# A sort between two expert layers: where the overlap test, the tile tables and the first weight splits stand

## What was changed

The overlap test (with `e_hot`) becomes `expert_clashes`, and it, `tile_tables` and `tile_words` now come after the index list and the first gather's index column. `expert_bases` stands after the first seven slots of one-hots. Low parts 0 and 1 of expert 0 stand ahead of the wait for TensorE's counts, 2 and 3 ahead of the wait for the last place matmuls, 4 after the index column. TensorE's matmuls on `e_cmp` and `e_hot` move to match, and GpSimd, which read the tables after a wait for the index list alone, now waits for the tables too.

```diff
@@ -485,6 +485,7 @@
                 if t.i is not None or t.n >= 3:
                     add_rows(t.plus(-3), field(word, k))
 
+            pool.wait_ge(s_eready, 1)
             end = m_rounds(pool, m_step, t_words[:, 2])
             word = pool.value_load(t_words[0:1, 2, dyn(end.i + end.c // 4, 1)], min_val=0, max_val=2 ** 30 - 1)
             for back in (3, 2, 1):
@@ -744,10 +745,6 @@
 
             pe.wait_ge(s_ecol, 1)
             pe.matmul(pl[0:E, 0:1], before[0:E, 0:E], e_col[:, 2:3], start=True, stop=True).then_inc(s_ebase, 1)
-            pe.wait_ge(s_ecmp, 1)
-            pe.matmul(pl[:, 0:ML], ones[0:E, 0:P], e_cmp[:, :], start=True, stop=True).then_inc(s_eid, 1)
-            pe.wait_ge(s_ehot, 1)
-            pe.matmul(py[0][:, 0:ML], ones[0:E, 0:P], e_hot[:, :], start=True, stop=True).then_inc(s_eclash, 1)
 
 
             def place(sl, first=False, last=False):
@@ -759,6 +756,8 @@
                               stop=last and k == K - 1).then_inc(s_hotused, 1)
 
             slots_before(lambda sl: place(sl, first=sl.c == 0))
+            pe.wait_ge(s_ecmp, 1)
+            pe.matmul(pl[:, 0:ML], ones[0:E, 0:P], e_cmp[:, :], start=True, stop=True).then_inc(s_eid, 1)
             slot_groups(pe, place, 0, SORT_GROUPS - 1)
             for sl in range(XT - SORT_RING, XT):
                 place(At(None, sl), last=sl == XT - 1)
@@ -821,7 +820,10 @@
                 for _ in range(n):
                     pe.matmul(bank[4][:, :], id_b[:, :], wsp[:, 0, 0, 0:D], start=True, stop=True)
 
-            keep_busy(18)
+            keep_busy(12)
+            pe.wait_ge(s_ehot, 1)
+            pe.matmul(py[0][:, 0:ML], ones[0:E, 0:P], e_hot[:, :], start=True, stop=True).then_inc(s_eclash, 1)
+            keep_busy(6)
             pe.wait_ge(s_mready, 1)
             pe.wait_ge(s_eready, 1)
             transpose_h(At(None, 0))
@@ -1037,11 +1039,19 @@
             x_rounds(dve, step)
 
 
+            def split_low(e, n):
+                dve.wait_ge(s_whi, e * WPART + (n + 1))
+                at = slice(n * WP, (n + 1) * WP)
+                dve.tensor_tensor(wsp[:, dyn(e % SLOTS, 1), 1, at], wst[:, dyn(e % 2, 1), at], wsp[:, dyn(e % SLOTS, 1), 0, at],
+                                  ALU.subtract).then_inc(s_wlo, 1)
+
             s = s_ms
             done[0] = 0
             dve.wait_ge(s_mm, XT)
             dve.tensor_reduce(m_cnt[:, :], mm[:, :, :], AX, ALU.add).then_inc(s_mcnt, 1)
             alone(s, dve.tensor_tensor_scan(flat(m_run), ones[:, 0:E * XT], flat(mm), 0.0, ALU.mult, ALU.add))
+            for n in range(2):
+                split_low(0, n)
             dve.wait_ge(s_mcnt, 1)
             dve.wait_ge(s_msum, 1)
             offsets(s, pg[:, 0:E], pg[:, E:2 * E], m_tot, m_toti, m_off, m_run[:, :, XT - 1], m_cnt, E, 1)
@@ -1065,20 +1075,26 @@
             dve.tensor_scalar(e_col[:, 2:3], e_tiles[:, 0:1], 1.0, None, ALU.max).then_inc(s_ecol, 1)
 
 
-            for n in range(2):
-                ins = dve.tensor_scalar(e_from[:, n:n + 1], e_tiles[:, 1:2], float(P), -float((2 - n) * P), ALU.mult, ALU.add)
-            alone(s, ins)
-            for n in range(2):
-                alone(s, dve.scalar_tensor_tensor(e_seen[:, :], pg[0:E, P:2 * P], float((n + 1) * P - 1), ones[0:E, 0:P],
-                                                  ALU.is_le, ALU.mult, accum_out=e_span[:, 0, n:n + 1]))
-                alone(s, dve.scalar_tensor_tensor(e_seen[:, :], pg[0:E, 2 * P:3 * P], e_from[:, n:n + 1], ones[0:E, 0:P],
-                                                  ALU.is_le, ALU.mult, accum_out=e_span[:, 1, n:n + 1]))
-            alone(s, dve.tensor_tensor(e_over[:, :], e_span[:, 0], e_span[:, 1], ALU.is_ge))
-            alone(s, dve.tensor_tensor(e_clash[:, :], e_over[:, 0:1], e_over[:, 1:2], ALU.max))
-            dve.wait_ge(s_ebase, 1)
-            alone(s, dve.tensor_copy(e_col[:, 3:4], pl[0:E, 0:1]))
-            dve.tensor_scalar(e_cmp[:, :], iota_f[0:E, 0:ML], e_col[:, 3:4], None, ALU.is_ge).then_inc(s_ecmp, 1)
-            dve.tensor_scalar(e_hot[:, :], iota_f[0:E, 0:ML], e_col[:, 3:4], e_clash[:, 0:1], ALU.is_equal, ALU.mult).then_inc(s_ehot, 1)
+            def expert_bases():
+
+                dve.wait_ge(s_ebase, 1)
+                alone(s, dve.tensor_copy(e_col[:, 3:4], pl[0:E, 0:1]))
+                dve.tensor_scalar(e_cmp[:, :], iota_f[0:E, 0:ML], e_col[:, 3:4], None, ALU.is_ge).then_inc(s_ecmp, 1)
+
+            def expert_clashes():
+
+                for n in range(2):
+                    ins = dve.tensor_scalar(e_from[:, n:n + 1], e_tiles[:, 1:2], float(P), -float((2 - n) * P), ALU.mult, ALU.add)
+                alone(s, ins)
+                for n in range(2):
+                    alone(s, dve.scalar_tensor_tensor(e_seen[:, :], pg[0:E, P:2 * P], float((n + 1) * P - 1), ones[0:E, 0:P],
+                                                      ALU.is_le, ALU.mult, accum_out=e_span[:, 0, n:n + 1]))
+                    alone(s, dve.scalar_tensor_tensor(e_seen[:, :], pg[0:E, 2 * P:3 * P], e_from[:, n:n + 1], ones[0:E, 0:P],
+                                                      ALU.is_le, ALU.mult, accum_out=e_span[:, 1, n:n + 1]))
+                alone(s, dve.tensor_tensor(e_over[:, :], e_span[:, 0], e_span[:, 1], ALU.is_ge))
+                alone(s, dve.tensor_tensor(e_clash[:, :], e_over[:, 0:1], e_over[:, 1:2], ALU.max))
+                dve.tensor_scalar(e_hot[:, :], iota_f[0:E, 0:ML], e_col[:, 3:4], e_clash[:, 0:1], ALU.is_equal, ALU.mult).then_inc(s_ehot, 1)
+
             tiles = m_tot[0:1, 1, E - 1:E]
 
             def tile_tables():
@@ -1124,22 +1140,16 @@
                 dve.tensor_tensor(colh[:, r], grid(ML), of_slot(0, ML), ALU.is_equal).then_inc(s_hot, 1)
 
             slots_before(onehots)
-            slot_groups(dve, onehots, 0, SORT_HALF)
-            tile_tables()
-            tile_words()
-            slot_groups(dve, onehots, SORT_HALF, SORT_GROUPS)
+            expert_bases()
+            slot_groups(dve, onehots, 0, SORT_GROUPS)
+            for n in range(2, 4):
+                split_low(0, n)
             dve.wait_ge(s_hotused, XT * K)
 
             alone(s, unfilled(s, pu[0][:, 0:ML], m_fix, m_row[:, 0:ML], ML))
             dve.tensor_copy(g_i[:, :], m_row[:, 0:4]).then_inc(s_gi, 1)
             dve.sem_inc(s_mready, 1)
 
-
-            def split_low(e, n):
-                dve.wait_ge(s_whi, e * WPART + (n + 1))
-                at = slice(n * WP, (n + 1) * WP)
-                dve.tensor_tensor(wsp[:, dyn(e % SLOTS, 1), 1, at], wst[:, dyn(e % 2, 1), at], wsp[:, dyn(e % SLOTS, 1), 0, at],
-                                  ALU.subtract).then_inc(s_wlo, 1)
 
             def hT_out(t):
                 b = t.mod(2)
@@ -1191,8 +1201,10 @@
                 with dve.Else():
                     part(t, lambda c: None)
 
-            for n in range(WPART):
-                split_low(0, n)
+            split_low(0, 4)
+            expert_clashes()
+            tile_tables()
+            tile_words()
             dve.wait_ge(s_eready, 1)
             hT_out(At(None, 0))
             hT_out(At(None, 1))
```

## What the kernel has to compute

```python
x = x + tanh(g_xattn) * xattn(layernorm(x), token_ids, ctx)   # 4 experts, chosen by token id
x = x + tanh(g_ffn) * moe(layernorm(x))                        # 32 experts, the top 8 for each of 2048 tokens
# moe:
scores = softmax(x @ wg.T); weights, idx = top_k(scores, 8); weights /= weights.sum(-1)
order = argsort(idx.reshape(-1))                               # pairs of token and expert, by expert
xs = x[t_s]                                                    # 16384 rows of 512
h = silu(ragged_dot(xs, w1)) * ragged_dot(xs, v1)              # F = 192
out = zeros.at[t_s].add(ragged_dot(h, w2) * w_s[:, None])
```

## The kernel as it stood

| what | value |
|---|---|
| kernel time, median of 3 | 807.17 us (806.26 to 808.07) |
| the profiled execution | 809.66 us, span 807.9 us |
| TensorE busy | 734.3 us (91%) |
| VectorE busy | 560.6 us (69%) |
| 182 to 205 us: granted clock, TensorE busy | 0.50, 6.45 us of 23 |
| 205 to 235 us: granted clock, TensorE busy, VectorE busy | 0.73, 17.88 and 28.54 us of 30 |
| 235 to 246 us: granted clock, TensorE busy | 1.00, 7.47 us of 11 |
| 300 to 800 us: granted clock, TensorE busy | 0.99, 490.59 us of 500 |
| VectorE idle ahead of the totals (L881), for TensorE's counts | 1.13 us |
| VectorE idle ahead of the index list (L938), for the last place matmuls | 1.51 us |
| the eight place matmuls of a slot (L758), at 233.55 us | 0.73 us |
| first transposes of the second layer, start to the next matmul; the eight fillers (L822) behind them | 0.45 us; 1.89 us |
| first up-projection matmul of the second layer (L666) starts | 246.08 us |

### Its profile

One profiled execution on the slowest core, in us unless ns is written; L12 is line 12 of the kernel. 1 busy time (PEld: TensorE's weight loads), 2 busy tenths in 40 slices (PEclk: granted clock), 3 DMA queues, 4 the chain that ended last, 5 costly groups with the idle time before them and its releaser, 6 DMA issues.

```text
span 807.9 us, 24778 instructions
## 1 busy us (share of the span) xinstructions
PE 734.3 (91%) x5432; PEld 461.3 (57%) x5433; DVE 560.6 (69%) x1909; ACT 422.3 (52%) x983; POOL 529.0 (65%) x459
## 2 busy tenths in 40 slices
PE   4699999982568999999999999999999999999993
PEld 3446656652445666566666666666656666666661
DVE  7557888888976677666767666666677676666651
ACT  3467777752653555455545544545455465445431
POOL 2458888882014777766777676777667767767673
PEclk9699999995779999999999999999999999999996
DMA  7712332321018999999999999999999999998885
GB/s 268 247 52 81 120 108 93 120 95 68 1 26 243 210 222 203 258 228 209 214 243 247 216 210 201 239 226 244 212 212 213 245 234 220 206 256 164 144 152 77
DMA packets 85313, 145.96 MB, mean 181 GB/s; under 512 B 8960, under 2 KB 41728, under 8 KB 85280
## 3 DMA queue, kind: packets, MB, share of 16 engines
q0 software_dynamic: 38592, 98.25, 55.4%
q1 hardware_dynamic: 46688, 47.34, 18.7%
HBM read 94.32 MB, written 51.23 MB: 180 GB/s over the span
## 4 chain that ended last, share of the span: by engine, by line
PE 71%; DVE 12%; issue 5%; POOL 4%; DMA 3%; ACT 2%; SPq 1%; ACTq 1%; DVEq 1%; POOLq 0%
PE bank L666 39%; PE bank L772 8%; PE bank L803 4%; PE bank L808 4%; PE bank L807 4%; PE bank L805 4%; PE bank L804 4%; PE bank L793 3%; DVE st L958 2%; DMA table<-zero_row 1%; DVE CT L1122 1%; DVE CT L1124 1%; POOL rs L396 1%; DVE x1b L1002 1%; DMA out_rows<-x1b,x_to 1%
## 5 line engine op out<-in xcount | busy, mean ns | idle before, releaser
L474 POOL DMA_INDIRECT out_rows<-cstage,s_i x148 | 239.6, 1619 | 115.6 <-issue 57.7
L666 PE MATMUL bank<-wsp,xT 128*128 x1776 | 312.8, 326 | 1.7 <-DVE xT L1148 1.7
L666 PEld LDWEIGHTS bank<-wsp,xT 128*128 128x128 f16 x1776 | 168.0, 98 | 97.4 <-issue 2.0
L463 POOL DMA_INDIRECT xg<-table,g_i x152 | 152.8, 1005 | 98.9 <-DVE g_i L1134 44.4
L1177 DVE SCALAR_TENSOR_TENSOR th<-sil,gw,bank 128x192 f32<-128x192 f32 x148 | 60.9, 411 | 139.2 <-ACT sil L585 130.6
L1141 DVE TENSOR_TENSOR wsp<-wst,wsp (+1 forms) x160 | 101.6, 684 | 40.5 <-ACT wsp L568 39.0
L585 ACT ACTIVATE sil<-bank 128x192 f32<-128x192 f32 x148 | 48.8, 330 | 132.9 <-PE bank L666 132.6
L590 ACT ACTIVATE guhl<-th 128x192 bf16<-128x192 f32 x148 | 53.7, 363 | 112.9 <-DVE th L1177 112.8
L1148 DVE COPY xT<-bank 128x1024 f16<-128x1024 f16 x150 | 102.4, 682 | 4.5 <-PE bank L772 4.5
L575 ACT ACTIVATE cstage<-bank 128x512 f32<-128x512 f32 x148 | 87.3, 590 | 25.9 <-PE bank L808 25.7
L568 ACT ACTIVATE wsp<-wst (+1 forms) x160 | 92.8, 619 | 10.4 <-issue 7.7
(11 more groups left out here) (220 smaller groups left out, 1022.3 us busy)
## 6 DMA issues: line engine op xcount, KB each, us to landing
wst<-in_L_ffn_w SPq DMA_DIRECT2D x32, 384.0 KB
wst<-in_L_ffn_v SPq DMA_DIRECT2D x32, 384.0 KB
wst<-in_L_ffn_w SPq DMA_DIRECT2D x32, 256.0 KB
wst<-in_L_ffn_w SPq DMA_DIRECT2D x64, 128.0 KB
cstage<-in_ctx SPq DMA_DIRECT2D x4, 1024.0 KB, 6.9
xg<-table,g_i POOLq DMA_INDIRECT x152
out_rows<-cstage,s_i POOLq DMA_INDIRECT x148
table<-zero_row SPq DMA_DIRECT2D x4, 272.0 KB, 11.0
```

What stands on the lines that cost most here:

```text
L463: pool.indirect_dma_start(hrow_w[:, r], None, table, bass.IndirectOffsetOnAxis(ap=g_i[:, r:r + 1], axis=0))\
L474: pool.indirect_dma_start(out, bass.IndirectOffsetOnAxis(ap=s_i[:, r:r + 1], axis=0), ysb[:, r], None, compute_op=ALU.add).then_inc(s_add[ ...
L666: mm_ = pe.matmul(dst, lhs[:, (part * KD + k) * P:(part * KD + k + 1) * P], weights(w, k), start=first and k == 0 and (part, w) == (0, 0), ...
```

## Timing with the edit

The edit saved 0.53% of the run time.

The changed kernel takes 803.75 us (median of 7 runs, 800.76 to 804.82) where the kernel before takes 807.17 us (7 runs, 805.12 to 810.76). The ratio is 0.9947, 95% interval 0.9931 to 0.9963: 0.53% faster, or about 4.3 us, interval 3.0 to 5.6.

A forecast was written before the change was run, and what follows sets the result against it. The prediction took VectorE's chain of waits to bound the sort and TensorE the rest: 6.3 us won less 1.4 given back makes 4.9 net, somewhat less for semaphore hops, hence 802.6 us, range 800.9 to 805.2.

The forecast's parts named there:

- the main term: On VectorE in the sort: work moved out ahead of the index column makes that column ready 6.3 us earlier.
- The smaller term: Behind the index column: tables ready at 243.5 delay TensorE's second transposes from 244.37 to 245.8, giving 1.4 us back.
- The index column comes 6.3 us sooner.: In the sort on VectorE: 2.68 plus 4.24 us removed, less 0.45 for base and compare and 0.2 for low parts.
- Of that, 1.4 us is given back at the second transposes, since the first ones wait for the tables.: Behind the index column: tables at 243.5, then first transposes 0.45 and fillers 1.89, put second transposes at 245.8, not 244.37.
- The gathers are covered by the longer wait.: Behind the index column: the longer wait for the tables hides the gathers, so they add no loss to the sum.
- its rival: Loop entry: TensorE at half clock loses 3.2 us, third expert's weights delay gathers 3 us; about 808.9 us; slower 0.04.
- The clock holds, with idle stretches of 1.4 and 2.1 us.: On TensorE: new idle stretches of some 1.4 and 2.1 us, near the harmless 1.72 us, leave the granted clock unchanged.
- What is won up to the first up-projection is kept to the end, as TensorE bounds the loop.: Behind the sort: TensorE bounds the kernel, so the gain up to the first up-projection should reach the end whole.

## Afterwards

### Why the prediction was right

The prediction was 802.6 us, range 800.9 to 805.2, faster with a chance of 0.88. Measured were 803.75 us and 4.3 us less by the ratio (3.0 to 5.6), where 4.9 had been forecast before semaphore hops. The direction and the main term were right by their mechanism. The smaller term, what is given back behind the index column, came near its number by luck: another path gave it back.

**Main cause.** The change works by putting VectorE's work under time in which VectorE used to wait. The overlap test and the tile tables, 2.4 and 4.0 us of short instructions, now run while the first gathers are in flight, and four of the five low parts, 2.5 us, in two waits of the sort. The index column that starts the gathers is written 41.3 us behind the start of the mask count instead of 47.4, 6.1 us sooner. Of this, 1.0 us is given back because the second gather now lands 8.9 us behind that column instead of 7.9: the third expert's weight load, which the low parts release, goes out together with the gathers. The first up-projection starts 1.76 us behind that landing in both kernels, and so 5.1 us sooner (57.1 to 52.0). Neither half of the change does it alone. With the low parts put back behind the index column the kernel took 806.2 us, ratio 0.9990 to the kernel before, since the tables were then done 2.0 us later. With the low parts moved alone, tables and test left in place, it took 809.65 us, ratio 1.0040.

Point by point:

- *The index column comes 6.3 us sooner.* It came 6.1 us sooner in one trace of the changed kernel and 6.45 in the other. Between the two stands the place matmul group of the last slot, which in the first ran at half clock for a part (1.06 us after 0.73).
- *Of that, 1.4 us is given back at the second transposes, since the first ones wait for the tables.* The times came as forecast: the tables were done 7.0 us behind the index column, and the second transposes moved from 7.98 to 9.37 us behind it. But the first up-projection does not hang on them. In six of eight traces it started 1.75 to 1.76 us behind the landing of the second gather, while its distance from the second transposes was 0.99 to 1.71 us. Two runs show it. With TensorE's wait for the tables moved behind the transposes, the first transposes started 0.9 us sooner relative to the column, and the up-projection only 0.2. With the overlap test alone put back, the column came 1.61 us later, the tables at the same time, and the up-projection 1.63 us later. By the tables alone it could have started at 51.1 us instead of 52.0 (an estimate from the kernel with the low parts put back, in which it followed the tables by 2.86 us).
- *The gathers are covered by the longer wait.* This step failed: the sum put the delay of the gathers at nothing, and it is the whole of what was given back. With the low parts done sooner, the third expert's weights are requested 0.1 us ahead of the first gather. With the low parts moved alone the first transposes started 6.4 us behind the index column instead of 4.8, and with that load held back, 4.6; the second gather landed at 9.1 instead of 7.9, and 6.0 with the load held. The prediction had this delay in its rival alone, as an estimate of 3 us; it was 1.5 us for the first gather in the changed kernel (6.2 after 4.7) and 1.0 us for the second. The Trainium skill, "DMA: Bandwidth & Descriptors", section "Issuing engines are not separate DMA queues", says that DMAs from different engines run on the same 16 DMA engines and interleave. The traces agree: a gather issued by GpSimd came 1.6 us later once a load issued by SyncE went out with it.
- *The clock holds, with idle stretches of 1.4 and 2.1 us.* It held in one of two traces. The idle stretch ahead of the transposes was 2.0 us in both, but the fillers behind it ran at full clock in one (1.89 us for eight) and in part at half clock in the other (2.96 us). There it cost 0.7 us: the second gather had landed at 49.72, and the up-projection started 2.48 us behind it instead of 1.76. How often this happens in the timed runs is not shown, and the gap between the forecast 4.9 us and the measured 4.3 lies within the interval.
- *What is won up to the first up-projection is kept to the end, as TensorE bounds the loop.* TensorE is 99 to 100% busy between 300 and 500 us in the changed kernel, at full granted clock.

The sum also took each piece of work by its length, whichever place it left. The runs show two roles. The place of the overlap test does not change when VectorE is done (the tables were done at 48.28 us with it put back, against 48.27), but it starts the gathers 1.6 us sooner, and all of that arrives; without the move the kernel took 804.78 us, ratio 0.9975 instead of 0.9947, with intervals that overlap. The low parts change when VectorE is done. Putting them back made the tables 2.0 us later, which cost 1.1 us in the trace, as the gathers had left 0.85 us of room, and 0.43% of the time in the timed runs.

Open is the size of two losses. In the timed runs the low parts alone cost 3.2 us (1.9 at the least by the interval), and putting them back in the changed kernel 3.5 us, where the stretch in their single traces shows 1.4 and 1.1 us. For the first, the mean granted clock of its timed runs, 0.9606 against 0.9652, may make some 1.2 us of the rest (an estimate). For the second, the mean granted clock is 0.965 in the timed runs of both kernels, and the rest is not explained.

### What to carry to other kernels

When an engine works in order, moving its work from one place to another gains nothing by itself. It gains when the work then stands under another unit's time, here a gather's flight, and the sum to make is the one up to the last thing that the next stage waits for, on every engine. Fill that flight until the engine's work and the transfer end together. Here the second gather ended last, with the tables some 0.85 us ahead of it, so shortening the tables further would gain nothing, and holding the weight load back in the changed kernel up to that much (an estimate; it was not run). An event that matches its forecast time does not show that it is the one that counts: look for what keeps a constant distance to the next stage when something else is moved. Where a move finishes a buffer sooner, ask which transfer that releases: the bulk load that the low parts released early went out together with the gathers that everybody waited for, and, with the low parts moved alone, cost more than the move brought. The Trainium skill, "Perfetto Trace Analysis", section "Optimization Strategy", advises to find what each gap of the engine waits for and then to make those dependencies start sooner; in this case the gaps of 1.13 and 1.51 us on VectorE were filled at a cost of some 0.3 us, and it was the transfer released by filling them that had to be watched.

### What the runs showed of the hardware

- An indirect gather of 128 rows of the table released its reader 4.6 to 4.8 us after its index column was written, with no weight load requested in the first 3.4 us; with a weight load of about 1.3 MB requested 0.1 us ahead of it, 6.3 to 6.5 us (three kernels). The second gather behind it landed 7.9 us after the column, 8.8 to 9.1 with that load, and 6.0 with the load held until it had landed.
- After an idle stretch of 2.0 us TensorE's next matmuls ran at full clock (2.4 GHz) in one execution of the same program and partly at half of it (1.2 GHz) in another; after 3.3 us they ran partly at half clock.
- From the landing of the second gather to the first up-projection TensorE took 1.75 or 1.76 us in six of eight traces, with eight transposes, the register loads and waits long since met between them. The copy of the second tile's transposed rows is not what it waits for: in the changed kernel the up-projection starts at 241.77 us and that copy ends at 241.81.
